# The attention of the next token chunk inside the expert pairs of this one

**Profiler page.** How to read it: one execution, slowest core, us unless ns; L and a number is a source line. 1 busy time by engine, 2 the same in 40 slices (tenths; PEclk the granted TensorE clock), 3 DMA queues, 4 the chain that set the end, 5 groups by cost and what they waited for, 6 DMA issues and landing times. The chain is left out here.

```text
span 1890.3 us, 99197 instructions
## 1 busy us (share of the span) xinstructions
PE 1661.3 (88%) x44176; PEld 977.6 (52%) x44176; DVE 1112.3 (59%) x1907; ACT 692.8 (37%) x903; POOL 90.8 (5%) x76
## 2 busy tenths in 40 slices
PE   8789999988999999889999989999999477777777
PEld 6756666666455555645555564343333253535453
DVE  5357777764677777477777743333333345464645
ACT  2223333322333333223333325555555234343434
POOL 0000000000000000000000000000000103030304
PEclk9899999999999999999999999999999668686859
DMA  6145656543788888278888725555554200000000
GB/s 225 19 124 165 171 164 169 165 138 94 245 276 272 275 271 259 65 242 275 275 278 279 256 67 124 122 122 120 118 119 108 63 1 12 0 11 0 6 0 6
DMA packets 132988, 269.36 MB, mean 142 GB/s; under 512 B 30365, under 2 KB 81118, under 8 KB 132766
## 3 DMA queue, kind: packets, MB, share of 16 engines
q1 hardware_dynamic: 95254, 154.87, 32.6%
q10 hardware_dynamic: 37640, 113.18, 16.1%
HBM read 138.99 MB, written 102.76 MB: 128 GB/s over the span
## 5 line engine op out<-in xcount | busy, mean ns | idle before, releaser
L520 ACT ACTIVATE b_buf<-ps 128x1024 f32<-128x1024 f32 x256 | 261.7, 1022 | 636.1 <-PE ps L401 616.3
L635 DVE STREAM_TRANSPOSE u_sb<-ps 128x1024 f32<-128x1024 f32 x256 | 312.3, 1220 | 152.1 <-PE ps L364 152.1
L653 DVE STREAM_TRANSPOSE y_sb<-ps 128x512 f32<-128x512 f32 x378 | 248.3, 695 | 226.3 <-PE ps L416 226.3
L401 PEld LDWEIGHTS ps<-consts,u_sb 64*64 64x64 f32 x16384 | 272.2, 136 | 124.1 <-issue 124.1
L401 PE MATMUL ps<-consts,u_sb 64*64 64x64 f32 x16384 | 298.3, 222 | 11.5 <-DVE u_sb L635 6.9
L643 DVE STREAM_TRANSPOSE x_turned_g<-b_buf 128x512 f32<-128x512 f32 x384 | 242.2, 670 | 0.0
L390 PE MATMUL ps<-x_in,conv_sb 64*64 64x512 f32 x1536 | 208.2, 609 | 34.5 <-ACT b_buf L520 20.8
L364 PE MATMUL ps<-tt,consts 64*64 64x256 f32 (+1 forms) x2048 | 215.7, 442 | 9.7 <-DMA tt<-mixed 9.6
L416 PE MATMUL ps<-x_turned_g,consts 32*64 32x256 f32 x6144 | 218.7, 388 | 5.3 <-issue 3.6
L416 PEld LDWEIGHTS ps<-x_turned_g,consts 32*64 32x64 f32 x6144 | 115.9, 131 | 128.5 <-issue 110.5
L426 PEld LDWEIGHTS ps<-consts,y_sb 128*32 128x32 f32 x7560 | 88.5, 112 | 118.1 <-DVE y_sb L653 110.4
(11 more groups left out here) (145 smaller groups left out, 1354.7 us busy)
## 6 DMA issues: line engine op xcount, KB each, us to landing
x_pixels<-b_buf ACTq DMA_DIRECT2D x192, 512.0 KB
x_in<-x_pixels SPq DMA_DIRECT2D x192, 512.0 KB, 5.4
mixw<-in_mix_w SPq DMA_DIRECT2D x150, 128.0 KB
tt<-mixed SPq DMA_DIRECT2D x512, 30.0 KB
mixw<-in_mix_w ACTq DMA_DIRECT2D x10, 640.0 KB
tt<-mixed SPq DMA_DIRECT2D x268, 20.0 KB
tt<-mixed ACTq DMA_DIRECT2D x244, 20.0 KB
x_in<-in_x_cols SPq DMA_DIRECT2D x64, 64.0 KB, 2.0
```

What stands on the lines that cost most here:

```text
L401: last = mm(x_ps[x * 64:(x + 1) * 64, y, t * 64:(t + 1) * 64], u_sb[y * 64:(y + 1) * 64, t * 128 + x * 64:t * 128 + (x + 1) * 64], inv_h[y ...
L520: act.activation(b_buf[u][:, :], x_f, ACT.Gelu).then_inc(act_b, 1)
L635: dve.transpose(u_sb[:, :].rearrange("p (x o b) -> p o x b", o=C, b=2), u_ps.rearrange("p k (n o q) -> p o (k n) q", o=C, q=4)).then_inc(d ...
L653: last = dve.transpose(y_to[:, :].rearrange("p (k c q) -> p c k q", c=C, q=4)[:, n * 16:(n + 1) * 16], ps[:, banks + 4 * n:banks + 2 + 4 * ...
```

**Starting point.**

| | before |
|---|---|
| median of 3 runs | 1892.93 us (1884.35 to 1896.15) |
| the profiled execution's own time | 1892.08 us |
| its span | 1890.3 us |
| TensorE busy, share of the span | 1661.3 us, 88% |
| VectorE | 1112.3 us, 59% |
| ScalarE | 692.8 us, 37% |
| GpSimd | 90.8 us, 5% |
| mean granted TensorE clock | 0.927 of full speed |

**Reference program.**

```python
h = _L0_tok_ref(x, ...)                                  # (64, 64, 64): the tower
h = h + _L0_attn_ref(_layernorm(h, axis=-1), ...)
h = h + _L0_ffn_ref(_layernorm(h, axis=-1), ...)

def _L0_attn_ref(src, Wq, bq, Wk, bk, Wv, bv, Wo, bo):
    q, k, v = src @ Wq.T + bq, src @ Wk.T + bk, src @ Wv.T + bv
    ...
    prob = jax.nn.softmax(scores, axis=-1)
    prob = jnp.where(mask, prob, 0.0)
    return jnp.einsum('bij,bjd->bid', prob, v) @ Wo.T + bo

def _L0_ffn_ref(x, gate_w, gate_b, w1, b1, w2, b2, gamma, beta):
    topk_vals, topk_idx = jax.lax.top_k(x @ gate_w + gate_b, 2)
    topk_w = jax.nn.softmax(topk_vals, axis=-1)
    h = jax.nn.relu(jnp.einsum('bsh,ehf->bsef', x, w1) + b1)
    expert_out = jnp.einsum('bsef,efh->bseh', h, w2) + b2
    sel = jnp.take_along_axis(expert_out, topk_idx[:, :, :, None], axis=2)
    y = x + jnp.sum(topk_w[..., None] * sel, axis=2)
    return layernorm(y) * gamma + beta
```

**Modification.** The loop over chunks is written out as Python loops. The attention and routing of a chunk are cut into 15 stages (`STAGES`). Chunk 0's stages run ahead of the pairs; in pair `p` (from 1) of chunk `c` each engine does stage `p - 1` of chunk `c + 1`. The sums and the third norm of chunk `c - 1` run in pairs 2 and 3 (`LAG`) of chunk `c`. What then lives longer gets two buffers (`tok_h2`, `tok_n2`, `x_hl`, `gate_t`, `z_sb`) or a set of its own (`stat3`, `centred3`, `squares3`). The banks are split: 0 to 4 for the pairs (two `up`, one `spread`, two `down`), 5 to 7 for everything else. Half of the copies of the spread gates move from VectorE to ScalarE. The same arithmetic is done.

```diff
-STEPS = {"pe": 14, "act": 13, "dve": 62}
+CHUNKS = TOK // CH
+STEPS, END_STEPS = {"pe": 12, "act": 11, "dve": 50}, 12
+STAGES, LAG = 15, 3
...
-        UP_BANK, GATE_BANK, DOWN_BANK = (0, 1, 6), (2, 3), (4, 5)
+        UP_BANK, GATE_BANK, DOWN_BANK = (0, 1), 2, (3, 4)
...
         @block.tensor
+            def project(n):
+                for s in range(2):
+                    act_past(s, n, 3)
...
+                    mm(bank[0:D, 5, :], attn_sb[:, 0:D], xt[:, COLS[s]], start=True, stop=True).then_inc(t_pe[s], 1)
+                    if s == 1:
+                        dve_past(0, n, "k")
+                    mm(bank[0:D, 6, :], attn_sb[:, D:2 * D], xt[:, COLS[s]], start=True, stop=True).then_inc(t_pe[s], 1)
+                    act_past(1 - s, n, (3, 5)[s])
                     for t in TILES[s]:
-                        last = mm(bank[:, 6 + s, t % HT * 66:(t % HT + 1) * 66], xt[:, tok(t)],
+                        last = mm(bank[:, 7, t % HT * 66:(t % HT + 1) * 66], xt[:, tok(t)],
...
+            def up(c, k):
+                half, e = k // E, k % E
+                if c * EXPERT_STEPS + k >= 2:
+                    pe.wait_ge(relu_done, c * EXPERT_STEPS + k - 1)
...
+            def attention_stage(n, at):
+                if at == 0:
+                    reorder(n)
+                elif at == 2:
+                    turn_tokens(n)
+                elif at == 3:
+                    project(n)
+                elif at == 4:
+                    scores(n)
+                elif at == 6:
+                    turn_probabilities(n)
+                elif at == 7:
+                    mix_values(n)
+                elif at == 8:
+                    project_out(n)
+                elif at == 10:
+                    turn_normed(n)
+                elif at == 11:
+                    gate_scores(n)
+                elif at == 13:
+                    turn_gates(n)
+                elif at == 14:
+                    bias_sums(n)
+
+            for at in range(STAGES):
+                attention_stage(0, at)
+            up(0, 0)
+            spread(0, 0)
+            up(0, 1)
+            for c in range(CHUNKS):
                 for p in range(PAIRS):
-                    if 2 * p + 3 < steps:
-                        up(2 * p + 3)
-                    if p + 1 < PAIRS:
-                        spread(p + 1)
-                    down(p)
-                    if 2 * p + 4 < steps:
-                        up(2 * p + 4)
+                    if p + 1 < PAIRS:
+                        up(c, 2 * p + 2)
+                    elif c + 1 < CHUNKS:
+                        up(c + 1, 0)
+                    if p + 1 < PAIRS:
+                        spread(c, p + 1)
+                    elif c + 1 < CHUNKS:
+                        spread(c + 1, 0)
+                    down(c, p)
+                    if p == LAG - 1 and c >= 1:
+                        turn_z(c - 1)
+                    if c + 1 < CHUNKS and p >= 1:
+                        attention_stage(c + 1, p - 1)
+                    if p + 1 < PAIRS:
+                        up(c, 2 * p + 3)
+                    elif c + 1 < CHUNKS:
+                        up(c + 1, 1)
+            turn_z(CHUNKS - 1)
 
         @block.scalar
...
+                elif at == 3:
                     for s in range(2):
...
+                        act.wait_ge(t_pe[s], n * STEPS["pe"] + 3)
+                        act.activation(q_t[:, COLS[s]], bank[0:D, 5, :], ACT.Copy).then_inc(t_act[s], 1)
+                        act.wait_ge(t_pe[s], n * STEPS["pe"] + 5)
+                        act.activation(flat(v_sb[:, PART[s], :]), bank[:, 7, 0:HT * 66], ACT.Copy).then_inc(t_act[s], 1)
...
+            for c in range(CHUNKS):
+                for p in range(PAIRS):
+                    if p == LAG and c >= 1:
+                        end_root(c - 1)
+                    if p + 1 < PAIRS:
+                        rectify(c, 2 * p + 2)
...
+                    if p + 1 < PAIRS and p % 2 == 1:
+                        keep_spread(c, p + 1)
...
+                    if c + 1 < CHUNKS and p >= 1:
+                        attention_stage(c + 1, p - 1)
+                    if p + 1 < PAIRS:
+                        rectify(c, 2 * p + 3)
...
         @block.vector
...
+            def attention_stage(n, at):
+                if at == 0:
+                    spreads(n, tok_h, 1)
+                elif at == 1:
+                    normed(n, tok_n, 1, "n1")
+                elif at == 3:
+                    keep_k(n)
+                elif at == 4:
+                    less_maximum(n)
+                elif at == 5:
+                    probabilities(n)
+                elif at == 7:
+                    keep_o(n)
+                elif at == 8:
+                    add_attention(n)
+                    spreads(n, tok_h2[n % 2], 2)
+                elif at == 9:
+                    normed(n, tok_n2[n % 2], 2)
+                    halves(n)
+                elif at == 11:
+                    two_best(n)
+                    places(n)
+                elif at == 12:
+                    gates(n)
...
+            for c in range(CHUNKS):
                 for p in range(PAIRS):
-                    if p + 1 < PAIRS:
-                        keep_spread(p + 1)
-                    weigh(p)
+                    if p % 2 == 0:
+                        keep_spread(c, p + 1)
+                    weigh(c, p)
+                    if p == LAG - 1 and c >= 1:
+                        end_sums(c - 1)
+                    if p == LAG and c >= 1:
+                        end_tokens(c - 1)
+                    if c + 1 < CHUNKS and p >= 1:
+                        attention_stage(c + 1, p - 1)
+            end_sums(CHUNKS - 1)
+            end_tokens(CHUNKS - 1)
```

More of the change, by code:

```diff
@@ L727, in attention_and_experts @@
         o_t = sb("o_t", [D + 1, CH])
-        tok_h2 = sb("tok_h2", [128, CT, D])
-        tok_n2 = sb("tok_n2", [128, CT, D])
+        tok_h2 = [sb(f"tok_h2_{u}", [128, CT, D]) for u in range(2)]
+        tok_n2 = [sb(f"tok_n2_{u}", [128, CT, D]) for u in range(2)]
         n2_hl = sb("n2_hl", [128, CT, 2, D], f32r)
-        x_hl = sb("x_hl", [128, CH], f32r)
+        x_hl = [sb(f"x_hl_{u}", [128, CH], f32r) for u in range(2)]
         logit = sb("logit", [128, CT, E])
@@ L741, in attention_and_experts @@
         gate_hl = sb("gate_hl", [128, CT, 128 // E, E], f32r)
-        gate_t = sb("gate_t", [128, CH], f32r)
+        gate_t = [sb(f"gate_t_{u}", [128, CH], f32r) for u in range(2)]
         relu = [sb(f"relu{u}", [128, HALF]) for u in range(4)]
@@ L745, in attention_and_experts @@
         weighed = [sb(f"weighed{u}", [128, HALF]) for u in range(2)]
-        z_sb = sb("z_sb", [128, CH])
+        z_sb = [sb(f"z_sb_{u}", [128, CH]) for u in range(2)]
         acc1 = sb("acc1", [128, CT, D])
@@ L775, in attention_and_experts @@
         down_done, added, spread_done, spread_kept = (sem(n) for n in ("down_done", "added", "spread_done", "spread_kept"))
+        z_made, z_kept, z_turned, e_act, e_dve = ([sem(f"{n}{s}") for s in range(2)] for n in ("z_made", "z_kept", "z_turned", "e_act", "e_dve"))
         counted = [st_out]
@@ L812, in store @@
                 for s in range(2):
[L813 to L822, removed]
+                    sp.wait_ge(e_dve[s], END_STEPS * (c + 1))
+                sp.dma_start(out_rows[c:c + 1].rearrange("c p t w -> p (c t) w"), tok_o[:, :, :]).then_inc(st_out, 16)
+            for c in range(CHUNKS):
+                if c + 1 < CHUNKS:
+                    for s in range(2):
+                        sp.wait_ge(t_pe[s], c * STEPS["pe"] + 1)
+                    load(c + 1)
+                if c >= 1:
+                    store(c - 1)
+            store(CHUNKS - 1)
+            sp.wait_ge(st_out, 1 + 16 * CHUNKS)
         @block.gpsimd
@@ L834, in _ @@
             gp.tensor_tensor(whole(w1_l), whole(w1_raw), whole(w1_h).bitcast(f32), ALU.subtract).then_inc(weights_cut, 1)
-            with gp.Fori(0, TOK // CH) as c:
+            for c in range(CHUNKS):
                 for s in range(2):
-                    gp.wait_ge(t_act[s], c * STEPS["act"] + 12)
+                    gp.wait_ge(z_kept[s], c + 1)
                 for p in range(PAIRS):
@@ L850, in _, with cols @@
             pe.wait_ge(tail_init, 5)
[L851 to L865, removed]
-                for s in range(2):
+            def cols(t):
+                return slice(t % HT * 128, (t % HT + 1) * 128)
@@ new lines, in tok, with act_past, dve_past, reorder @@
+            def tok(t):
+                return slice(t * 128, (t + 1) * 128)
+            def act_past(s, n, k):
+                pe.wait_ge(t_act[s], n * STEPS["act"] + k)
+            def dve_past(s, n, name):
+                pe.wait_ge(t_dve[s], n * STEPS["dve"] + PLACE[name])
+            def reorder(n):
+                pe.wait_ge(ld_tok, n * 16 + 16)
+                for s in range(2):
+                    if n >= 1:
+                        if s == 0:
```

(259 more changed lines are left out.)

255 lines of the change are left out of this document (108 added, 147 removed).

**Outcome.** New time over old: 0.9655, so faster.

| | before | after |
|---|---|---|
| median of 4 runs, side by side | 1888.84 us (1884.35 to 1896.15) | 1824.57 us (1817.32 to 1830.88) |
| ratio after / before | | 0.9655, 95% interval 0.9602 to 0.9708 |
| span of the profiled execution | 1890.3 us | 1815.5 us |
| TensorE busy | 1661.3 us, 88% | 1633.3 us, 90% |
| VectorE / ScalarE busy | 1112.3 / 692.8 us | 1098.4 / 699.2 us |

The kernel is 64 us faster in the medians. Of the 74.8 us between the two profiled spans, 4.1 lie in front of the tail (the first transposes of tokens start at 1504.08 and at 1500.01 us, in code that both share) and 70.2 between the first GpSimd add of chunk 0 and the end.

A forecast was written before the change was run, and what follows sets the result against it. TensorE was taken as the limit, with at least 57 us a steady chunk. The tail was 45 + 3 x 70 + 42 + 12 = 309 us against 386, 77 less, so 1816 us, range 1785 to 1855.

The forecast's parts named there:

- A steady chunk at 70 us: Tail, each chunk with the neighbouring chunk's chains inside its pairs: at least 57 us of TensorE work plus 13 of new waits.
- The reasons given for the waits: In the pairs, 13 us: copies ahead of a 683 ns relu, shared banks, fewer `up` and `spread` banks, ScalarE's roots delayed.
- the sums as "a little" TensorE work: Sums inside the pairs: a little TensorE work beside 16 us of chains and 40 of pairs, at least 57 us a chunk.
- VectorE at 46 us and ScalarE at 44: Steady chunk: VectorE's 52 us less eight 692 ns copies moved to ScalarE, so 46; ScalarE 38 + 6 = 44; TensorE limits.
- The first attention at 45 us: Start of the tail: attention of chunk 0, run bare ahead of the pairs, takes 45 us.
- The last chunk's pairs at 42 us, the end at 12: End of the tail: last chunk's pairs, without attention, take 42 us; last sums and store take 12.
- The sum: Whole tail: 45 + 3 x 70 + 42 + 12 = 309 us against 386, 77 less, so 1816 us.
- The forecast's way to a slower kernel: Waits in the pairs keep TensorE's clock at 0.50: 127 us a chunk, 2025 us in all; slower by over 1%: 0.02.

**Why the prediction was close, and which of its terms were off.**

**The main cause.** A chunk's attention ran alone before, with TensorE idle or at half clock; in the pairs of the chunk in front it costs far less, and a chunk's period fell from 96 or 97 us to 66.5, 72.3 and 73.5. (A period runs from the first GpSimd add of a chunk to that of the next.) With the attention alone taken out of the pairs again and all else kept, the kernel took 1884.59 us against 1888.8 before (ratio 0.9988, 0.9960 to 1.0016); with the sums alone taken out, it kept most of its gain (1833.40 us against 1824.57).

**By what it gains.** In the second period the same matmuls took TensorE 62.25 us where they had taken 72.23, and its idle time went from 24.3 to 10.1 us: 10 us by the clock and 14 by filled waits, out of 96.57 down to 72.31. The forecast had counted on both. That the clock counts by itself was shown apart: the serial kernel with idle transposes in its waits held a clock of 1.00 in two periods of three, these fell from 96 to 84.1 us and it took 1851.41 us (ratio 0.9821, 0.9764 to 0.9878). That leaves 12 us of the second period that only the overlap gives.

The Trainium skill, "TensorE: Matmul & The Clock Gate", Part 1, says that an idle array runs at 1.2 GHz and activity releases it to 2.4. The trace agrees: 0.50 for the projections after 3.3 idle us, where the waits of the serial kernel held too few idle transposes, and 1.00 when they were filled.

**The terms.**
- *A steady chunk at 70 us: TensorE's 57 and 13 of new waits.* Measured 66.5, 72.3 and 73.5, with TensorE busy 59 to 64 and idle 8 to 10. That the sum holds is in part luck, as 2 to 7 us too little work and 3 to 5 us too much waiting nearly cancel. The work was put at full clock, and the periods ran at 0.97, 0.93 and 0.91; with the norm put ahead of the sums one period ran at 1.00, and TensorE was busy 58.2 us in it. The reasons given for the waits hold only in part: relus behind a stage's copies cost TensorE 2.1 us in the second period, and its longest wait, 3.6 us, was for something else.
- *The step that failed: the sums as "a little" TensorE work, on a VectorE that at 46 us was not the limit.* VectorE was indeed busy only 48 of 72 us, but it works its list in order, and the sums stood in front of the next chunk's norm. So TensorE waited those 3.6 us for the norm, ScalarE stood 3.96 us with a relu behind the root that it waited to take, and TensorE's clock fell to 0.63 from 1628 to 1632 us. With the norm put first, and the root and the last steps of the third norm one pair later, the wait was 0.5 us, the two periods were 4.8 and 7.7 us shorter and the kernel took 1807.52 us.
- *VectorE at 46 us and ScalarE at 44.* VectorE was busy 48 us in the periods with sums, some 2 of them because of GpSimd's adds (see the last section), and ScalarE 39, in part because it loads a function table of 1.28 us four times a chunk where it loaded one six times before.
- *The first attention at 45 us.* Up to the first GpSimd add it took 48.6, and before the change 49.1 on the same count; 45 is near the 44 us of a chunk's attention alone and leaves out the first pair's way to GpSimd.
- *The last chunk's pairs at 42 us, the end at 12.* Measured 43.2 and 11.4. Before, the last pairs took 35.8 us. In the kernel with the attention taken out of the pairs, those without sums took 39.24 us, 2.52 us a pair against 2.37; so some 4 of the 7.4 us come with the sums. The rest comes with one `up` and one `spread` bank less and half of the gate copies on ScalarE, and no run parts these.
- *The sum.* 309 us was forecast for the tail, and from 1500.01 us to the end it took 315.5. The forecast gain was 77 us; the tail of the trace gives 70, the medians 64 (55 to 75 by the interval), so 1816 us was 9 us too low.
- *The forecast's way to a slower kernel: the clock stays at 0.50 in the pairs.* It did not stay there, as the mean clocks above show; only stretches fell.

**What to carry to other kernels.**

Before a serial chain is moved beside a busy engine, split its time into two: the waits, which overlap hides, and the slow clock of the engine that waits, which filling alone gives back. Here each was about half. Afterwards, look at the order in each engine's list and not only at its busy share: an engine busy for two thirds of a period still stops another when work that nobody waits for stands in front of work that somebody does.

**What the runs showed of the hardware that was not expected.**

VectorE's operations with both inputs in SBUF became longer when GpSimd's add ran. In the three periods of the changed kernel the last step of the first two norms averages 780 ns and that of the third 961 ns, against 421 for both in the serial kernel, where no add runs beside them; the squares of the first two norms, which meet no add, keep 419. One such operation takes 410 ns at the least and 1508 at the most. Sums of the same shape that read a PSUM bank did not grow: two took 0.74 us at 1623.08 us, beside an add that started at 1623.24. A small step with one input did: the gates' 128x4 `TENSOR_SCALAR` took 1.15 us for two beside an add, where a single one takes 0.16 at the least.

```profile
L1285 DVE TENSOR_TENSOR tok_n<-centred,stat 128x256 f32<-128x256 f32 x12 | 8.9, 780 | 0.0
...
L1271 DVE TENSOR_TENSOR squares<-centred 128x256 f32<-128x256 f32 x12 | 4.5, 419 | 0.0
...
L1455 DVE TENSOR_TENSOR acc<-centred,stat 128x256 f32<-128x256 f32 x4 | 3.7, 961 | 0.0
```

One such place in the timeline, GpSimd's add and VectorE's pair of products, which takes 1.84 us for two and not 0.76:

```profile
1663.53 1.26 POOL L852 TENSOR_TENSOR z_sb<-z_sb,weighed 128x512 f32<-128x512 f32 x1 [4.38 <-DVE weighed L1481]
...
1663.57 1.84 DVE L1285 TENSOR_TENSOR tok_n<-centred,stat 128x256 f32<-128x256 f32 x2
```

Both kernels show it most plainly ahead of the first attention: VectorE's squares took 5.17 us after the change and 5.05 before while GpSimd subtracted for 4.67 us. The Trainium skill, "SBUF — State Buffer", section "SBUF: two separate sides", says that a VectorE operation with two SBUF inputs and a GpSimd operation that reads SBUF share a port pair as an exclusive lock, so that the later one waits for the whole of the earlier. The trace agrees: 1.84 less 0.76 is 1.08 us of the add's 1.26. In the three periods these two groups hold 8.9 + 3.7 us where 421 ns each would make 6.7, so some 2 us a chunk on VectorE come from it; what that costs the kernel is not shown.
